# One core, attention and routed experts: the second attention's opening and closing regrouped, and one table widening moved

### What is the reference?

```python
x = x + conv_attn(gn(x))             # 4 images of 32x32, 384 channels, 8 heads, relative position tables
t = to_tokens(x)                     # 4096 tokens
t = t + window_attn(ln(t))           # 64 memory rows and a causal band of 64, 8 heads
s = softmax(ln(t) @ gate_w + gate_b) # 4 experts, the best two kept and renormalized
t = t + sum_e gate_e * (gelu(ln(t) @ w1_e + b1_e) @ w2_e + b2_e)
```

### What does the change do?

In `attention`, the second table of head 1 is widened after the 17th transpose in place of ahead of the first:

```diff
                 widen_phase(0)
-                dve.wait_ge(second_in, 32)
-                widen(ext_second, tab_second, 1.0, second_set)
                 for x in range(WW):
                     turn_keys(0, x)
+                    if x == WW // 2:
+                        dve.wait_ge(second_in, 32)
+                        widen(ext_second, tab_second, 1.0, second_set)
```

```diff
-    BT = N // P
-    NBAT = NTT // BT
+    SIZES = [8, 8, 8, 4, 4]
+    NBAT, BT = len(SIZES), max(SIZES)
...
+        for k in range(NBAT - 1):
+            first, n = START[k] + SIZES[k] + G_AT, SIZES[k + 1]
+            for t in range(START[k], START[k] + SIZES[k]):
+                scatters.setdefault(first + (t - START[k]) * n // SIZES[k], []).append(t)
...
+                sp.dma_start(srow[:], ssum.rearrange("h (a f) -> (h a) f", a=P // HEADS)).then_inc(rec_in, 16)
+                sp.dma_start(wp0[:], w_proj0.rearrange("(t p) n -> p t n", p=P)).then_inc(w0_in, 16)
...
+                sp.wait_ge(rec_set, 1)
+                sp.dma_start(srec.rearrange("h (a f) -> (h a) f", a=P // HEADS), srow[:]).then_inc(rec_out, 16)
+                sp.wait_ge(rec_out, 16)
                 for t in range(OS):
                     load_tile(t)
+                sp.dma_start(wv[:], qkv_w[:, 2 * C:3 * C].rearrange("(t p) n -> p t n", p=P)).then_inc(wv_in, 16)
...
+                def memory_rows():
+                    dve.wait_ge(mem_in, 48)
+                    for i in range(1, VS):
+                        dve.tensor_copy(vp[0:MEM, i], vp[0:MEM, 0])
+                    dve.wait_ge(bq_in, 32)
+                    dve.tensor_scalar(bqk[:, 0], bqk[:, 0], SCALE, None, ALU.mult).then_inc(bq_set, 1)
+                    dve.wait_ge(row_in, 48)
+                    dve.wait_ge(gate_in, 32)
...
+                dve.wait_ge(rec_in, 16)
+                dve.reciprocal(srow[:], srow[:]).then_inc(rec_set, 1)
+                dve.memset(wqk[:].rearrange("p t a h e -> p (t a h) e")[:, :, HD:64], 0.0).then_inc(zer, 1)
...
+                    if i == 2:
+                        memory_rows()
...
                 list_tiles()
```

In `experts`, the rows of the first block are loaded after one slice of weights in place of four, VectorE splits two slices ahead of them in place of four, and ScalarE evaluates one column with Gelu ahead of its first work:

```diff
-                sp.wait_ge(listed, 2)
-                for j in range(SRING):
-                    load_weights(j)
+                load_weights(0)
                 load_tile(0)
+                for j in range(1, SRING):
+                    load_weights(j)
...
+                act.activation(hs[:, 0, 0:1], ident[:, 0:1], ACT.Gelu)
...
-                dve.wait_ge(made, 1)
-                list_tiles()
...
-                for j in range(AHEAD):
-                    split_w(j)
+                split_w(0)
+                split_w(1)
                 gate_tile(0)
                 for c in range(CT):
                     split_x(0, c)
+                for j in range(2, AHEAD):
+                    split_w(j)
```

More of the change, by code:

```diff
@@ L910, in window @@
     P_AT, L_AT, G_AT = S_AT + 2, S_AT + 3, S_AT + 4
-    BT = N // P
-    NBAT = NTT // BT
+    IMG = N // P
+    SIZES = [8, 8, 8, 4, 4]
+    NBAT, BT = len(SIZES), max(SIZES)
+    START = [sum(SIZES[:k]) for k in range(NBAT)]
+    TILES = ROUTED_TILES
+    tile_e, tile_b, own = plan
     OS, XS, VS, RS = 3, 13, 8, 12
@@ L967, in window @@
         idx = s.sb("idx", [P, NTT, 2], U32)
+        count_i = s.sb("count_i", [P, 32], I32)
+        count = s.sb("count", [P, 32])
+        counts = s.sb("counts", [P, EXPERTS])
+        steps = s.sb("steps", [P, 8])
+        te = s.sb("te", [P, EXPERTS + 1])
+        cx = s.sb("cx", [P, EXPERTS + 1])
+        over = s.sb("over", [P, EXPERTS, 8])
+        ge = s.sb("ge", [P, TILES, EXPERTS + 1])
+        blk = s.sb("blk", [P, 3, TILES])
         m0 = s.ps("m0", [P, 512])
@@ L974, in window @@
         ptr = s.ps("ptr", [P, 2, 4, P])
-        wl, zer, msk, made = s.sem("wl"), s.sem("zer"), s.sem("msk"), s.sem("made")
+        zer, msk, made = s.sem("zer"), s.sem("msk"), s.sem("made")
+        w0_in, wv_in, wqk_in, w1_in = s.sem("w0_in"), s.sem("wv_in"), s.sem("wqk_in"), s.sem("w1_in")
+        row_in, gate_in, bq_in, mem_in = s.sem("row_in"), s.sem("gate_in"), s.sem("bq_in"), s.sem("mem_in")
+        bq_set = s.sem("bq_set")
         rec_in, rec_set, rec_out = s.sem("rec_in"), s.sem("rec_set"), s.sem("rec_out")
@@ L993, in window @@
         xg_out = [s.sem(f"xg_out{i}") for i in range(RS)]
[L994 to L1080, removed]
+        counted, listed = s.sem("counted"), s.sem("listed")
         STEPS = NTT + G_AT
@@ L1086, in first_count, with chosen, batch_of @@
             return max(0, min(NTT, i - at))
-        def chosen(k, steps):
-            return (CHOOSE + PLACE) * k + steps
+        def chosen(k, n):
+            return (CHOOSE + PLACE) * k + START[k] + n
+        def batch_of(t):
+            return max(k for k in range(NBAT) if START[k] <= t)
         def batch_at(i):
             t = i - G_AT
-            return t // BT if 0 <= t < NTT and t % BT == BT - 1 else None
+            return next((k for k in range(NBAT) if t == START[k] + SIZES[k] - 1), None)
         def batches_before(i):
-            return first_count(i, G_AT) // BT
+            return sum(START[k] + SIZES[k] <= first_count(i, G_AT) for k in range(NBAT))
+        scatters = {}
+        for k in range(NBAT - 1):
+            first, n = START[k] + SIZES[k] + G_AT, SIZES[k + 1]
+            for t in range(START[k], START[k] + SIZES[k]):
+                scatters.setdefault(first + (t - START[k]) * n // SIZES[k], []).append(t)
         with nc.Block() as block:
@@ L1111, in load_tile @@
                     sp.dma_start(sin[:, t % OS], srec[:, tok]).then_inc(tile_in[t % OS], 16)
+                sp.dma_start(srow[:], ssum.rearrange("h (a f) -> (h a) f", a=P // HEADS)).then_inc(rec_in, 16)
+                sp.dma_start(wp0[:], w_proj0.rearrange("(t p) n -> p t n", p=P)).then_inc(w0_in, 16)
+                for k, b in enumerate((b_proj0, qkv_b[2 * C:3 * C], proj_b)):
+                    sp.dma_start(brow[:, k], b.rearrange("(o n) -> o n", o=1).broadcast_to([P, C])).then_inc(row_in, 16)
+                sp.wait_ge(rec_set, 1)
+                sp.dma_start(srec.rearrange("h (a f) -> (h a) f", a=P // HEADS), srow[:]).then_inc(rec_out, 16)
+                sp.wait_ge(rec_out, 16)
                 for t in range(OS):
                     load_tile(t)
+                sp.dma_start(wv[:], qkv_w[:, 2 * C:3 * C].rearrange("(t p) n -> p t n", p=P)).then_inc(wv_in, 16)
+                for t in range(CT):
+                    for a in range(2):
+                        sp.dma_start(wqk[:, t, a, :, 0:HD], qkv_w[t * P:(t + 1) * P, a * C:(a + 1) * C].rearrange(
+                            "p (h d) -> p h d", d=HD)).then_inc(wqk_in, 16)
+                sp.wait_ge(zer, 6)
+                for odd in range(2):
+                    sp.dma_start(bqk[ROWS[odd]], qkb[odd]).then_inc(bq_in, 16)
+                    sp.dma_start(kb[ROWS[odd], 0, 0, :, 0:MEM], mem_t.rearrange("d (t s) k -> s d t k", s=2)[odd]).then_inc(mem_in, 16)
+                    sp.dma_start(wp1[ROWS[odd]], proj_w.rearrange("(t s p) n -> s p t n", s=2, p=HD)[odd]).then_inc(w1_in, 16)
+                sp.dma_start(vp[0:MEM, 0], mem).then_inc(mem_in, 16)
+                sp.dma_start(gw[:], gate_w.rearrange("(t p) n -> p t n", p=P)).then_inc(gate_in, 16)
+                sp.dma_start(gb[:], gate_b.rearrange("(o n) -> o n", o=1).broadcast_to([P, EXPERTS])).then_inc(gate_in, 16)
                 for i in range(STEPS):
@@ L1158, in scatter @@
                 def scatter(t):
-                    pool.wait_ge(placed, t // BT + 1)
-                    if t % BT == 0:
-                        pool.wait_ge(token_set, t + BT)
+                    k = batch_of(t)
+                    pool.wait_ge(placed, k + 1)
+                    if t == START[k]:
+                        pool.wait_ge(token_set, t + SIZES[k])
                     for side in range(2):
@@ L1165, in scatter @@
                                                 row[:, t % RS, :], None).then_inc(xg_out[t % RS], 16)
-                bias_in(0)
+                wide = head_of[:].rearrange("h t p -> h (t p)")
+                pool.memset(wide, 1.0).then_inc(made, 1)
+                pool.memset(tri[:].rearrange("p j e -> p (j e)"), 1.0).then_inc(made, 1)
+                pool.memset(before[:], 1.0).then_inc(made, 1)
+                pool.memset(mask[:].rearrange("p a k -> p (a k)"), 0.0).then_inc(msk, 1)
+                pool.memset(ones[:], 1.0)
@@ new lines, in _ @@
+                pool.memset(ms[:, 0, :], 0.0)
+                pool.memset(te[:, 0:1], 0.0)
+                pool.memset(ge[:, :, EXPERTS:EXPERTS + 1].rearrange("p i e -> p (i e)"), 0.0)
+                pool.memset(row[:, :, TOKEN:XW], 0.0)
+                for e in range(EXPERTS):
+                    pool.memset(ebase[:, e:e + 1], float(e * T))
+                pool.iota(count_i[:], pattern=[[1, 32]], base=0, channel_multiplier=0)
+                pool.wait_ge(made, 3)
```

(152 more changed lines are left out.)

93 lines of the change are left out of this document (18 added, 75 removed).

### Where does the old version spend its time?

The page is one execution under the profiler, slowest core; times in us unless marked ns, Lnnn a source line. Parts: engine busy times, 40 slices in busy tenths (PEclk is TensorE's granted clock), DMA queues, the critical chain, the costliest instruction groups (busy, mean ns, idle before and its releaser), DMA issues. The chain is left out here.

```text
span 3715.7 us, 68375 instructions
## 1 busy us (share of the span) xinstructions
PE 3333.4 (90%) x25798; PEld 2462.5 (66%) x25798; DVE 1990.7 (54%) x3694; ACT 1529.2 (41%) x3147; POOL 1504.4 (40%) x1269
## 2 busy tenths in 40 slices
PE   5968989898989899999949999999499999999998
PEld 4834656566656565666634665566388888888887
DVE  5143666666666766665633444434355555555554
ACT  2125646464655655543613554455222222222221
POOL 0003535252524353533512333444445555555554
PEclk9976999999999999997969999999799999999999
DMA  4357373545445373633331011111244445444542
GB/s 163 127 161 199 101 183 112 154 135 148 137 146 142 136 166 109 167 78 80 89 70 35 27 33 40 48 37 38 96 128 124 124 113 137 124 124 113 137 128 64
DMA packets 344740, 415.66 MB, mean 112 GB/s; under 512 B 87240, under 2 KB 307640, under 8 KB 339824
## 3 DMA queue, kind: packets, MB, share of 16 engines
q1 hardware_dynamic: 329376, 383.50, 36.1%
q0 software_dynamic: 15040, 27.80, 4.0%
HBM read 287.92 MB, written 151.95 MB: 118 GB/s over the span
## 5 line engine op out<-in xcount | busy, mean ns | idle before, releaser
L1722 POOL TENSOR_TENSOR wr<-stage,wr 128x768 fp32r<-128x768 f32 x228 | 432.2, 1946 | 447.5 <-DVE wr L1868 447.5
L1774 PE MATMUL pd<-wr,hr 128*128 128x384 f32 x2736 | 518.0, 337 | 11.1 <-DVE yo L1889 11.1
L1762 PE MATMUL pu<-xb,wr 128*128 128x512 f32 x2052 | 517.3, 396 | 1.4 <-DVE xb L1881 1.4
L717 POOL TENSOR_TENSOR pr<-ug,wt 128x768 f32<-128x768 f32 (+5 forms) x192 | 200.3, 1043 | 782.2 <-DMA ug<-us 378.6
L1774 PEld LDWEIGHTS pd<-wr,hr 128*128 128x128 f32 x2736 | 485.1, 188 | 36.1 <-issue 18.0
L1762 PEld LDWEIGHTS pu<-xb,wr 128*128 128x128 f32 x2052 | 379.8, 188 | 72.0 <-DVE xb L1881 1.8
L1814 ACT ACTIVATE hs<-pu,b1e 128x512 f32<-128x512 f32 x228 | 157.5, 691 | 654.4 <-PE pu L1762 654.4
L870 ACT ACTIVATE pt<-ptp 128x512 f32<-128x512 f32 x512 | 275.0, 588 | 364.0 <-PE ptp L611 363.7
L755 DVE CUSTOM_DVE_ANT_0 pr<-ps_s,pr 128x1024 f32<-128x1024 f32 x256 | 313.0, 1224 | 187.2 <-PE ps_s L598 178.4
L1903 DVE CAST hr<-hs 128x512 fp32r<-128x512 f32 x228 | 177.2, 777 | 329.7 <-ACT hs L1814 329.6
L713 POOL TENSOR_TENSOR pr<-ug,wt 128x32 f32<-128x32 f32 (+5 forms) x192 | 200.4, 1044 | 374.7 <-PE rtp L626 372.2
(11 more groups left out here) (231 smaller groups left out, 5504.1 us busy)
## 6 DMA issues: line engine op xcount, KB each, us to landing
stage<-in_w SPq DMA_DIRECT2D x456, 192.0 KB, 2.6
ug<-us SPq DMA_DIRECT2D x1024, 60.0 KB, 2.1
us<-kk SPq DMA_DIRECT2D x96, 480.0 KB, 2.5
xg<-blank SPq DMA_DIRECT2D x132, 196.0 KB, 3.0
tvx<-tve SPq DMA_DIRECT2D x120, 192.0 KB, 3.3
xr<-xg SPq DMA_DIRECT2D x19, 784.0 KB, 4.4
qg<-qs SPq DMA_DIRECT2D x128, 96.0 KB, 2.8
us<-pt SPq DMA_DIRECT2D x16, 480.0 KB, 2.6
```

What stands on the lines that cost most here:

```text
L1722: pool.tensor_tensor(wr[:, LO, j % WRING], stage[:, j % SRING], wr[:, HI, j % WRING].bitcast(F32), ALU.subtract).then_inc(w_lo, 1)
L1762: mm = pe.matmul(pu[:, j % RING, :], wr[:, a, j % WRING, c, :], xb[:, i % 2, b, c, :], start=(n == 0), stop=(n == 3 * CT - 1))
L1774: mm = pe.matmul(pd[:, t, 0:C], hr[:, a, j % RING, t * P:(t + 1) * P], wr[:, b, j % WRING, CT:2 * CT, :], start=(q == 0 and n == 0), stop= ...
```

### How long did it take before?

| what | value |
|---|---|
| median of 3 runs | 3713.12 us (3711.99 to 3714.22) |
| profiled execution, its span | 3717.65 us, 3715.7 us |
| TensorE busy, VectorE busy | 90%, 54% of the span |
| last operation of the first attention's output sums starts | 1887.74 us |
| first product of the experts starts | 2703.90 us |
| residual sums (L1425) of steps 34, 35 and 37 of the second attention start | 2556.64, 2575.47, 2600.48 us |

### What happened to the run time?

Faster: a run takes 0.99% less time than it did.

The changed kernel takes 3677.44 us, the median of 4 runs (3668.79 to 3680.73), against 3712.55 us before: 35.1 us less. The ratio is 0.9901, with a 95% interval from 0.9884 to 0.9919, which is 30 to 43 us. The execution that was profiled took 3668.79 us, the shortest of the four; its span is 3666.3 us, 49.4 us under that of the profile before, which took 3717.65 us and so more than its own median.

The account below looks back on a forecast made before the run. TensorE is busy 90% of the span, but the change acts where it waits: 5 + 15 + 21 - 6 = 35 us saved, giving 3678 us, with a range of 3666 to 3693 us.

Parts of the forecast that it names:

- The change acts on stretches in which TensorE waits: Opening of the first attention and both seams around the second: savings there, less costs inside the second attention, shorten the span.
- Opening of the second attention: From the load of the sums to the first product: 29.6 us become an estimated 13 us; 15 us saved after copies.
- the copies of the memory rows: Copies in step 2 of the second attention, forecast to give about 2 us of its opening's saving back.
- Closing: End of the second attention up to the experts: fewer scatters, hidden list, earlier rows and shorter choice save 21 us.
- The eight scatters: Closing of the second attention: 16 scatters, one every 1.27 us, become 8, which saves 10.1 us.
- the smaller choice: Closing of the second attention: a choice over four tiles is about 1.5 us shorter.
- The list: Closing seam: the list of blocks, 5.3 us after the stage's start, moves under the scatters.
- The earlier rows: Experts' opening: the first rows, issued 6.6 us after the list, are issued some 4 us sooner.
- Fifth batch: Among the second attention's steps: an added batch delays them, taken as a cost of 5 us.
- Two tiles scattered in one step: In the second attention's steps: scattering two tiles in one step costs 1 us.
- Opening of the first attention: TensorE's 8.88 us stand for VectorE's transposes goes; as later phases also wait for stores to DRAM, 5 us are saved.
- The way to the other side: Second attention: late constants in step 2, fifth batch and doubled scatters lose about 40 us, giving 3722 us; slower 0.02.

### Why was the prediction right, and where its terms were off?

The main cause is the two seams of the second attention, in which TensorE waited on chains of loads, scatters and list making that were longer than they had to be. Its opening gave 19.7 us (29.6 us from its first load to its first product before, 9.9 us after), and its closing up to the experts' first product 19.4 us (67.7 us before, 48.3 us after, counted from the last residual sum). The batch that shortens the closing costs 4.3 to 7.1 us among the steps ahead of it. These are figures of profiles, of which there is one of the kernel before and two of the changed kernel, from two sessions. The forecast was 3678 us and the measured median is 3677.44 us, but that they meet this closely is partly luck: the forecast's own terms, as measured, add up to 37 to 40 us saved in place of 35, and the runs of one kernel spread over 12 us.

- **The change acts on stretches in which TensorE waits, though it is busy 90% of the span.** Right. TensorE's busy time is 3333.4 us before and 3326.5 us after, 7 us apart, where the span is 49 us shorter.

- **Opening of the second attention, forecast 15 us.** Right in kind and too small: 19.7 us. The chain of load, reciprocal, store and tile was taken as 13 us because weights queue among its transfers; it took 9.9 us, so they hardly held it up. The 2 us that the copies of the memory rows, now in step 2, were to cost there weren't lost: from the first projection to the fifth tile's first residual sum it is 39.4 us after, the copies included, and 40.0 us before (39.0 to 41.0 us in the profiles of the changed kernel and its variants). With the three tiles put behind the constants, still in one block, the first product came 15.2 us later and the kernel took 3689.35 us, so the order of the loads is most of it. The other 4.5 us, the removed blocks among them, weren't taken apart.

- **Closing, forecast 21 us.** 19.4 us. The eight scatters saved 10.1 us, as forecast (8 times 1.27 us), and the smaller choice and its surroundings 1.7 us (forecast 1.5). The list saved 5.1 us (forecast 5.3). The earlier rows were to save 4 us and saved 2.5 us: counted from the first load of weights they are issued 3.3 us and land 4.6 us sooner, but VectorE then waits for a slice of weights that its order has ahead of them, until 2648.04 us where the rows are there at 2645.06 us. With the experts' old opening order put back that stretch is 2.2 us longer. That the list costs nothing under the scatters is right, but only part of it is owed to them: made after the last scatter had landed, it lengthened the seam by 2.4 us and not by its 5.3 us, since the next stage starts 5.9 us after the scatter's landing in the changed kernel and 2.9 us after the list in this one.

- **Fifth batch, forecast to cost 5 us.** The choice that it adds among the steps is that of the fourth batch. It cost 4.3 us in one profile (29.4 us for the three steps up to the last residual sum, 25.1 us with four batches) and 7.1 us in the second (32.2 us). The mechanism held: TensorE stands 2.8 us for ScalarE's work, which VectorE could feed only after its choice. What the forecast lacked is the granted clock behind that wait: the next step runs at a mean of 0.80 of 2.4 GHz in one profile and 0.57 in the other, and takes 8.5 or 11.3 us.

- **Two tiles scattered in one step, forecast to cost 1 us.** Nothing that shows: the two steps that hold them, and neither hold nor follow a choice, take 10.58 us, as before.

- **Opening of the first attention, forecast 5 us.** 4.9 us between the two profiles; 315.3 us to the first score with the table's widening put back, 309.4 to 312.6 us in six profiles without. The stand of 8.9 us, in which TensorE waited for VectorE's transposes, went, and a new one of 4 us, on stores to DRAM, took its place, as the forecast had allowed.

- **The way to the other side,** the loss of 40 us by waits for constants in step 2, didn't come: the constants were there in time, and VectorE's copies start at 1923.24 us, with no idle time between them and its work of that step.

The first attention from its first score on is 5.7 us shorter in the first profile. That isn't counted as the change's: it takes 1565.9 to 1571.8 us in the profiles of the changed kernel and its variants, 1566.5 us with the table put back, and 1571.6 us before. Without it the stretches sum to 43.7 us saved in the first profile, and the medians differ by 35.1 us. In the second profile of the changed kernel the same stretches, against the same profile of before, sum to 39.4 us, because the second attention's steps took 5.5 us more, 4.6 us of it in the two steps behind a choice that ran at a lower granted clock. The medians of that session are 37.1 us apart. Nor is the one profile of before a middling run: it took 3717.65 us, above its median of 3712.55 us, and its step after the third batch is one of those at the lower clock. That the runs which weren't profiled differ in the same stretches is likely from this, and isn't shown.

The worth of each small part by the time alone isn't settled: of the kernels that differ by 2 to 8 us in a stretch, one has a median 7 us the other way. Their stretches are what tells them apart. Only the three tiles put behind the constants showed in the time itself.

### What carries over to other kernels?

At a seam between two stages, write down the one chain that the first product needs, issue that ahead of everything, and give each load a semaphore that is waited for at its first use; the constants then arrive under the first steps. Here the order alone was worth 15.2 us of 19.7; the semaphores weren't tried by themselves. Work that is done in batches leaves the whole last batch for the end: a small last batch is worth its extra choice when what it takes off the end (here eight scatters of 1.27 us and 1.7 us of the choice, 11.8 us) is more than the choice costs among the steps (here 4.3 to 7.1 us). When runs of one kernel spread over 12 us, judge a part of 2 to 5 us by its stretch in the profiles and not by the medians.

### What did the runs show of the hardware?

The same instructions of one step took 12.57 us or 14.42 us, and of another 8.51 us or 11.31 us, in two profiles of one kernel. In both pairs the granted clock, a mean over the step, was lower in the longer one (1.00 or 0.76, and 0.80 or 0.57 of 2.4 GHz). In both cases TensorE had just stood waiting for ScalarE, which VectorE's choice had held up (by 6.43 and 4.89 us in the first profile), and about as long in either profile: 2.59 and 2.61 us in the first step, 2.79 us in both for the second. These are the rows that end the two waits in the first profile (start, length, engine, line, work, idle time before it and its releaser):

```profile
2545.19 0.52 PE L1296 MATMUL m<-ident,row 128*128 128x128 f32 x3 [2.59 <-ACT kb L1612]
...
2592.00 0.43 PE L1277 MATMUL py<-ptw,vp 128*48 128x128 f32 x4 [2.79 <-ACT ptw L1620]
```

So the length of the wait alone doesn't tell which clock follows. In the waiting stretches, the opening of the second attention and the seam to the experts, the granted clock is 0.50, the level of 1.2 GHz, before and after the change. Here are the opening and the seam, the first two rows of the kernel before and the last two of the changed one (length, then busy us of TensorE, of its weight loads, of VectorE, ScalarE and GpSimd, granted clock, share of the DMA engines, GB/s):

```profile
1896.35:1929.83 33.48, 3.19 (x12) 2.70 (x13) 10.05 (x16) 2.25 (x7) 6.23 (x23) 0.50 0.76 156
2650.45:2703.90 53.45, 3.62 (x14) 2.42 (x14) 11.64 (x34) 1.79 (x3) 23.07 (x23) 0.50 0.48 156
1885.68:1899.43 13.75, 3.16 (x13) 2.70 (x13) 6.13 (x8) 0.00 (x0) 6.35 (x26) 0.50 0.69 213
2619.10:2654.79 35.69, 3.66 (x14) 2.43 (x14) 8.12 (x32) 3.28 (x5) 11.29 (x10) 0.50 0.53 168
```

The Trainium skill, page "TensorE: Matmul & The Clock Gate", section "What's actually happening", says that the throttled clock is the default and that activity releases it. The rows of the waiting stretches agree, at 0.50. The same section says that how many matmuls run at the low clock varies from run to run of one kernel. It says so of a kernel's start; the two steps, at 1.00 or 0.76 and at 0.80 or 0.57, show the like in the middle of one.

A scatter of 128 rows by GpSimd was seen as landed 3.1 us after its issue started, by the wait of VectorE in the kernel that made the list only after the last scatter had landed. The Trainium skill, page "DMA: Bandwidth & Descriptors", section "Anatomy of one DMA — SWDGE (gpsimd) path", gives a fixed cost of about 2.0 us for a DMA that GpSimd issues and a part that grows with its bytes; the 3.1 us from issue are of that order, and larger.

If the last scatter of the changed kernel lands after the same 3.1 us, 5.9 us pass from there to the first instruction of the next stage with no work in the profile; 2.9 us pass from the end of the list when VectorE ends last. So in these two kernels the stage's end took 3 us more behind the last scatter than behind VectorE's last instruction; why wasn't tried.
